# Expert tiles of an embedding, state-space and mixture-of-experts layer: each tile's rows gathered as four quarters and turned by VectorE in 32x32 blocks

## The chip, the cores and the metric

One core of one Trainium2 chip runs the whole program. The metric is device time in microseconds (us) of one execution. The kernel before was timed in three runs: 811.6, 812.12 and 816.64 us, median 812.12.

## The reference

```python
h = one_hot(x) @ embedding                     # 16 sequences of 128 tokens, 256 channels
h = h + mamba(layernorm(h), ...)               # state-space layer, 512 inner channels, 16 states
x2 = layernorm(h).reshape(2048, 256)
probs = softmax(x2 @ router_w.T)               # 8 experts
top_p, top_i = top_k(probs, 2);  top_p = top_p / (top_p.sum(-1) + 1e-8)
for e in range(8):
    u = gelu_tanh(x2 @ w1[e].T + b1[e])        # 256 -> 1024
    output += cw[:, e:e+1] * (u @ w2[e].T + b2[e])   # 1024 -> 256
h = h + output
```

Everything is float32. All inputs are random, and the kernel has to work for any routing of tokens to experts.

## The kernel before

The kernel has a front (embedding, norm, input projections, convolution), a long scan (64 steps of four 128x512 blocks, up to about 460 us in the profile), a short stretch that norms the result, routes each token to two experts and sorts the 4096 pairs of token and expert, and then the experts. Only the last two are touched by the change, apart from the loads of the experts' weights, which SyncE (SP) issues during the scan.

**The sorting.** Pairs are put in order of expert into 39 tiles (`TILES`) of 128 slots, each tile with one expert. `from_t`, `gate_t` and `to_t` (128 x 39) hold for each slot of each tile the row of `x2` to read, its gate and the row of the output to add to; `tile_e` holds each tile's expert. VectorE (DVE) makes them at lines 1269 to 1342, with sums over partitions on TensorE (PE). `lists_ready` (L1275) says that the lists stand.

**A tile i, engine by engine** (buffer k = i mod 2):

- DVE writes the tile's 128 row numbers as integers to `from_u[k]` (`from_index`, L1278).
- GpSimd (POOL) gathers the 128 rows of 1 KB from `expert_in` in HBM to `xt[k]` with one indirect DMA (`load_x`, L571), so that slots lie on partitions.
- PE turns the two 128x128 halves of `xt[k]` through PSUM bank `xturn_ps` (`turn_x`, L1629), and ScalarE (ACT) copies them to `xT` (L848), so that channels lie on partitions. There is one `xT`.
- ACT copies the expert's first weights to `w1_now[k]` (`move_w1`, L853).
- PE multiplies: 32 matmuls of 128 columns to two PSUM banks (`up`, L1637 and L1363: 8 strips of hidden channels, two halves of the channels each).
- DVE adds the bias in PSUM, bank by bank (`bias_up`, L1285), and ACT takes the GELU of each bank to `hid[k]` (L861; `hid` is `hT` or `hact`).
- PE multiplies 16 times 256 columns with the second weights (`down`, L1645 and L1363).
- DVE writes the output rows' numbers to `to_u[k]` (L1294), adds the output bias and multiplies by the gate (`weigh`, L1297 and L1299), and POOL adds the rows to the output in HBM with an indirect DMA that accumulates (`add_y`, L583), which waits for the one before to land.

**The order on each engine** is written out by hand, in loops over two tiles a turn. PE: `up(i+1)`, `turn_x(i+2)`, `down(i)`. DVE: wait until tile i+2 has landed, `from_index(i+3)`, `bias_up(i+1)`, `weigh(i)`. POOL: `load_x(i+3)`, `add_y(i)`. ACT: `move_w1(i+3)`, `gelu(i+2)`, `xT_copy(i+3)`. The matmuls of all parts of the kernel are issued by the helper `mm`, so that all have the line L1363.

**The weights.** `w1_sb` keeps all eight experts' first weights in SBUF: on partition p the rows p and 128+p of the expert's 256x1024 matrix (`load_w1`, L373, one DMA of 1 MB an expert). SP issues six of them during the scan, between the loads of the scan's `c_bc`, and two at its end, ahead of the loads of `b2` and `b1`. Six of the eight second weights (`load_w2`, L376) are loaded once tiles 0 to 3 have landed.

## Time and profile before

| what | value |
|---|---|
| median of the three runs | 812.12 us |
| the profiled execution | 809.83 us |
| its span, first to last instruction | 808.1 us |
| scan and front, up to the last `x2` work | about 475 us |
| routing and sorting, up to `lists_ready` | to 501.5 us |
| experts, tiles 0 to 38 | 502 to 799 us |

The profile is of one execution of the kernel. Its page gives the busy time of each engine; the views of the trace used below are the timeline (instructions by start), the chain of work that ended last, busy time by stretch (windows), and the instructions of one line, with the time their DMAs took to land. "Idle before" an instruction is time in which its engine did nothing, and the name behind the arrow what was found to end it.

### The profile page before, as it was taken

How to read it: one execution, taken by the hardware profiler on the slowest of the kernel's cores; microseconds unless marked ns; L12 is line 12 of the kernel's file. 1: busy time of each engine (PE TensorE's matmuls, PEld its weight loads, DVE VectorE, ACT ScalarE, POOL GpSimd, SP SyncE). 2: the span in 40 equal slices, each digit the busy share in tenths (PEclk: the TensorE clock that was granted, in tenths of full speed). 3: DMA queues.
4: the chain of work that ended last, by engine and by line, in shares of the span. 5: the costliest groups of instructions: out<-in, count | busy, mean ns of one | idle time of the engine just before them, and what ended most of it. 6: DMA issues, size and time to landing. Idle time of an engine off the chain costs nothing.

```text
span 808.1 us, 14840 instructions
## 1 busy us (share of the span) xinstructions
PE 713.0 (88%) x4834; PEld 614.3 (76%) x4835; DVE 531.3 (66%) x877; ACT 549.5 (68%) x834; POOL 486.0 (60%) x308
## 2 busy tenths in 40 slices
PE   2999948887899889988999854999999999999994
PEld 1444436877799788987898744899999999999993
DVE  3796689998999899989999759333333333333331
ACT  1489999999999999999999410544444444544430
POOL 6756408999999999999999601033333333333322
PEclk9999978999999999999999987799999999999998
DMA  5400011111111253125314216174222212222121
GB/s 118 75 2 2 2 41 40 53 53 46 59 46 49 93 168 106 46 88 165 105 46 150 73 54 162 53 215 133 37 39 39 34 31 39 39 39 32 33 32 20
DMA packets 46301, 53.65 MB, mean 66 GB/s; under 512 B 15952, under 2 KB 33808, under 8 KB 46128
## 3 DMA queue, kind: packets, MB, share of 16 engines
q1 hardware_dynamic: 38000, 40.74, 16.3%
q0 software_dynamic: 8256, 12.33, 9.1%
q8 instruction: 26, 0.43, 0.2%
q14 instruction: 19, 0.16, 0.1%
HBM read 43.61 MB, written 9.44 MB: 66 GB/s over the span
## 4 chain that ended last, share of the span: by engine, by line
PE 63%; ACT 21%; DVE 9%; issue 3%; POOL 2%; DMA 1%; POOLq 0%; DVEq 0%; ACTq 0%
PE bank L1363 48%; ACT arena L758 9%; ACT arena L764 9%; PE bank L1457 7%; PE bank L1469 5%; PE bank L1629 1%; DVE arena L1082 1%; DVE arena L966 1%; DVE hT L1082 1%; PE bank L1478 1%; POOL rows_sb L535 1%; ACT arena L749 0%; DVE arena L1266 0%; DMA h_res<-in_embedding,id_u 0%; POOL h_res L455 0%
## 5 line engine op out<-in xcount | busy, mean ns | idle before, releaser
L1082 DVE TENSOR_TENSOR_SCAN arena<-arena,bank 128x512 f32<-128x512 f32 x170 | 198.8, 1204 | 7.0 <-POOL g_own L535 2.5
L758 ACT ACTIVATE arena<-arena 128x512 f32<-128x512 f32 x256 | 182.1, 713 | 5.3 <-PE bank L1457 4.5
L1457 PE MATMUL bank<-ident,arena 128*128 128x128 f32 x1024 | 159.1, 279 | 27.1 <-ACT arena L758 19.3
L764 ACT ACTIVATE arena<-arena 128x508 f32<-128x508 f32 x256 | 180.7, 708 | 0.0
L583 POOL DMA_INDIRECT out<-rows_sb,to_u x39 | 61.9, 1588 | 174.2 <-DVE from_u L1278 81.7
L1457 PEld LDWEIGHTS bank<-ident,arena 128*128 128x128 f32 x1024 | 119.6, 143 | 51.1 <-issue 24.0
L1363 PEld LDWEIGHTS bank<-xT,arena 128*128 128x128 f32 x1248 | 149.4, 196 | 3.6 <-issue 1.7
L1363 PE MATMUL bank<-xT,arena 128*128 128x128 f32 x1248 | 149.9, 280 | 1.1 <-ACT xT L848 1.1
L535 POOL TENSOR_TENSOR rows_sb<-hT,c_bc 128x1024 f32<-128x1024 f32 x43 | 102.1, 2375 | 35.2 <-DVE hT L1082 33.6
L1082 DVE TENSOR_TENSOR_SCAN hT<-arena,bank 128x512 f32<-128x512 f32 x86 | 101.4, 1204 | 5.3 <-PE bank L1457 2.5
L535 POOL TENSOR_TENSOR g_own<-arena,c_bc 128x1024 f32<-128x1024 f32 x43 | 102.1, 2375 | 4.1 <-DVE arena L1082 2.5
L1285 DVE TENSOR_TENSOR bank<-bank,b1T 128x512 f32<-128x512 f32 x78 | 54.6, 699 | 73.6 <-PE bank L1363 73.6
L535 POOL TENSOR_TENSOR arena<-arena,c_bc 128x1024 f32<-128x1024 f32 x42 | 99.7, 2374 | 4.6 <-PE bank L1469 2.5
L853 ACT ACTIVATE arena<-arena 128x2048 f32 x39 | 74.5, 1910 | 30.7 <-SPq L424 22.3
L1297 DVE TENSOR_TENSOR rows_sb<-bank,h_res 128x256 f32<-128x256 f32 x39 | 16.5, 424 | 107.1 <-PE bank L1363 107.1
L1363 PE MATMUL bank<-arena,hT 128*128 x320 | 72.5, 379 | 1.1 <-DVE rows_sb L1299 1.1
L861 ACT ACTIVATE hT<-bank 128x512 f32<-128x512 f32 x40 | 23.9, 597 | 72.6 <-DVE bank L1285 72.6
L861 ACT ACTIVATE hact<-bank 128x512 f32<-128x512 f32 x38 | 22.7, 597 | 71.4 <-DVE bank L1285 71.4
L571 POOL DMA_INDIRECT rows_sb<-expert_in,from_u x39 | 38.8, 995 | 52.7 <-DVE from_u L1278 41.7
L1363 PE MATMUL bank<-arena,hact 128*128 x304 | 68.8, 379 | 0.0
L1363 PE MATMUL bank<-arena 128*128 128x256 f32 (+2 forms) x224 | 59.7, 392 | 9.7 <-DVE arena L1266 9.6
L1363 PEld LDWEIGHTS bank<-arena,hT 128*128 128x128 f32 x320 | 59.2, 190 | 8.7 <-issue 1.5
(213 smaller groups left out, 1004.5 us busy)
## 6 DMA issues: line engine op xcount, KB each, us to landing
c_bc<-c_rows SPq DMA_DIRECT2D x64, 256.0 KB, 3.2
arena<-in_w SPq DMA_DIRECT2D x16, 1024.0 KB, 6.7
expert_in<-hact SPq DMA_DIRECT2D x4, 512.0 KB, 4.4
out<-h_res SPq DMA_DIRECT2D x4, 512.0 KB, 5.2
arena<-in_w_in SPq DMA_DIRECT2D x1, 1024.0 KB, 5.2
h_res<-in_b SPq DMA_DIRECT2D x1, 1024.0 KB, 9.4
rows_sb<-expert_in,from_u POOLq DMA_INDIRECT x39, 2.8
out<-rows_sb,to_u POOLq DMA_INDIRECT x39, 3.8
```

What stands on the lines that cost most here:

```text
L535: nc.gpsimd.tensor_tensor(g_pair[u // 2 % 3], h_pair[u // 2 % 3], bc(c_bc[:, q % CSL, :], 1, 2, GW), ALU.mult).then_inc(s["g_ready"], 2)
L571: nc.gpsimd.indirect_dma_start(out=xt[:, k, :], out_offset=None, in_=x2_dram, in_offset=bass.IndirectOffsetOnAxis(ap=from_u[k][:, :], axis ...
L583: nc.gpsimd.indirect_dma_start(out=sum_dram, out_offset=bass.IndirectOffsetOnAxis(ap=to_u[k][:, :], axis=0), in_=yt[:, k, :], in_offset=No ...
L758: nc.scalar.activation(wT[:, q % WSL, j, :], dtuT[:, j, :], ACT.Copy, scale=bT[:, j, q:q + 1]).then_inc(s["wT_ready"], 1)
L764: nc.scalar.activation(seqs(decay[u % ASL])[:, :, 1:L], seqs(dt_sb[:, g, d, :])[:, :, 1:L], ACT.Exp, scale=a_sb[:, d, n:n + 1]).then_inc(s ...
L853: nc.scalar.activation(w1_now[:, k, :, :], w1_sb[:, bass.ds(e, 1), :, :].rearrange("p a k h -> p (a k) h"), ACT.Copy).then_inc(s["w1_moved ...
L861: nc.scalar.activation(hid[k][:, bass.ts(b, BANK)], up_ps[b][:, :], ACT.Gelu_apprx_tanh).then_inc(s["hid_ready"], 1)
L1082: nc.vector.tensor_tensor_scan(h_buf[u % HSL], decay[u % ASL], dbt_ps[u % DSL][:, :], 0.0, ALU.mult, ALU.add).then_inc(s["scan_ready"], 1)
L1285: nc.vector.tensor_tensor(up_ps[b][:, :].rearrange("p (k t) -> p k t", t=P), up_ps[b][:, :].rearrange("p (k t) -> p k t", t=P), b1T[:, bas ...
L1363: return nc.tensor.matmul(dst, lhsT, rhs, start=first, stop=last)
L1457: ins = nc.tensor.transpose(dbt_ps[u % DSL][:, bass.ts(j, P)], wT[:, q % WSL, j, bass.ts(d, P)], ident[:, :])
L1469: ins = nc.tensor.matmul(y_ps[d][:, bass.ts(j, P)], g_buf[u % GSL][:, bass.ts(j, P)], ident[:, :], start=(n == 0 and j == 0), stop=(n == N ...
```

## The change

- **Gathers.** A tile's rows are gathered as quarters. `x2` in HBM is also seen as 8192 rows of 64 channels (`x2_quarters`), and gather a of a tile (a = 0 to 3) puts into columns 64a to 64a+63 of `xt[k]`, on partition 32b+r, quarter b of the row of slot 32a+r. Each index is 4 x row + b.
- **The index.** `quarter_rows` (128 x 39 x 4) holds these numbers for all tiles. PE spreads `from_t` with four matmuls of 39 columns by `spread` (made from `ident` by POOL after the scan), into PSUM bank 4, and DVE multiplies by 4 and adds b (`strip`). `from_u[k]` is now 128 x 4.
- **The turn.** DVE transposes `xt[k]` in 32x32 blocks straight to `xT[k]` (128 x 256, one instruction); block columns are ordered so that partition 32b+r of half k holds channel 64b+32k+r. PE's two transposes and ACT's copy are gone. `xT` has two buffers.
- **The weights.** `load_w1` stores the rows in that channel order: four DMAs of 32 partitions in place of one of 128.
- **Tile 0** is still gathered as whole rows and turned by PE and ACT, with a DVE copy ahead that puts its channels in the new order (to `yt[0]`). Tile 1's index waits for the spread.
- **Order.** Gathers are issued four tiles ahead of the scatter-add in place of three (`load_x(i+4)`, `add_y(i)`), and wait for DVE's turn of tile i+2 in place of PE's.

```diff
             def load_w1(e):
-                sp.dma_start(w1_sb[:, e, :, :], w1[e].rearrange("(k p) h -> p k h", p=P)).then_inc(e_in[e], 16)
+                for b in range(QS):
+                    sp.dma_start(w1_sb[BLOCK * b:BLOCK * b + BLOCK, e, :, :],
+                                 w1[e][bass.ts(b, QW), :].rearrange("(k r) h -> r k h", r=BLOCK)).then_inc(e_in[e], 16)
...
+            pool.wait_ge(s["g_ready"], U)
+            chain.then(nc.gpsimd.tensor_copy(spread.rearrange("p a (b r) -> p a b r", r=BLOCK),
+                                             bc(ident.rearrange("p (a r) -> p a r", r=BLOCK), 2, QS, QS, BLOCK)))
...
-            def load_x(i, k, turned=True):
+            def load_x(i, k):
                 pool.wait_ge(s["from_ready"], i + 1)
-                if turned:
-                    pool.wait_ge(s["xt_turned"], i - 1)
+                if isinstance(i, int) and i == 2:
+                    pool.wait_ge(s["first_x_ordered"], 1)
+                elif not (isinstance(i, int) and i == 1):
+                    pool.wait_ge(s["xT_ready"], i - 2)
                 past()
-                nc.gpsimd.indirect_dma_start(
-                    out=xt[:, k, :], out_offset=None, in_=x2_dram,
-                    in_offset=bass.IndirectOffsetOnAxis(ap=from_u[k][:, :], axis=0)).then_inc(x_in[k], 16)
+                for a in range(QS):
+                    nc.gpsimd.indirect_dma_start(
+                        out=xt[:, k, bass.ts(a, QW)], out_offset=None, in_=x2_quarters,
+                        in_offset=bass.IndirectOffsetOnAxis(ap=from_u[k][:, a:a + 1], axis=0)).then_inc(x_in[k], 16)
...
-            with pool.Fori(0, (TILES - 5) // 2) as m:
+            with pool.Fori(0, (TILES - 7) // 2) as m:
                 for k in range(2):
-                    load_x(2 * m + k + 4, k)
+                    load_x(2 * m + k + 5, 1 - k)
                     add_y(2 * m + k + 1, 1 - k)
...
             def from_index(i, k):
-                nc.vector.tensor_scalar(from_u[k][:, :], from_t[:, bass.ds(i, 1)], 1.0, None,
-                                        ALU.mult).then_inc(s["from_ready"], 1)
+                nc.vector.tensor_scalar(from_u[k][:, :], quarter_rows[:, bass.ds(i, 1), :].rearrange("p i a -> p (i a)"),
+                                        1.0, None, ALU.mult).then_inc(s["from_ready"], 1)
+
+            def turn_x(k):
+                nc.vector.transpose(xT[k][:, :].rearrange("p (k a r) -> p a k r", k=KC, r=BLOCK),
+                                    xt[:, k, :].rearrange("p (a k r) -> p a k r", k=KC, r=BLOCK)
+                                    ).then_inc(s["xT_ready"], 1)
...
+            first_index()
+            dve.wait_ge(s["spread_set"], 1)
+            dve.wait_ge(s["rows_spread"], 1)
+            chain.then(nc.vector.tensor_scalar(quarter_rows.rearrange("p i a -> p a i"),
+                                               spread_ps[:, 0:QS * TILES].rearrange("p (a i) -> p a i", i=TILES),
+                                               float(QS), strip[:, 0:1], ALU.mult, ALU.add))
...
+            dve.wait_ge(x_in[0], 16)
+            nc.vector.tensor_copy(yt[:, 0, :].rearrange("p (k b r) -> p k b r", k=KC, r=BLOCK),
+                                  xt[:, 0, :].rearrange("p (b k r) -> p k b r", k=KC, r=BLOCK)
+                                  ).then_inc(s["first_x_ordered"], 1)
+            from_index(2, 0)
...
             bias_up(0)
-            dve.wait_ge(x_in[0], 16)
-            from_index(2, 0)
+            dve.wait_ge(x_in[1], 16 * QS)
+            turn_x(1)
+            from_index(3, 1)
...
                 for k in range(2):
                     i = 2 * m + k
-                    dve.wait_ge(x_in[1 - k], 16 * m + 16 + 16 * k)
-                    from_index(i + 3, 1 - k)
+                    dve.wait_ge(x_in[k], 16 * QS * m + (16 + 16 * QS if k == 0 else 32 * QS))
+                    turn_x(k)
+                    from_index(i + 4, k)
                     bias_up(i + 1)
                     weigh(i, k, chain)
...
                 for k in range(2):
                     i = 2 * m + k
                     up(i + 1, 1 - k)
-                    turn_x(i + 2, k, m + 1)
                     down(i, k)
```

How the rows stand on three engines, before and in the changed kernel. First PE, in its loop over the tiles: the second half of `up` and the start of `down` (L1363 is `mm`, L1629 the transposes, L1645 the read of the tile's expert). Before:

```order
L1363 MATMUL bank<-xT,arena 128x128 [waits hid_ready]
L1363 MATMUL bank<-xT,arena 128x128 x7
L1626 ISA
L1629 MATMUL bank<-ident,rows_sb 128x128 [waits xT_ready,xt_in0]
L1629 MATMUL bank<-ident,rows_sb 128x128
L1645 ISA
L1645 TENSOR_LOAD tile_e
L1645 ISA x2
L1647 ISA [waits yt_ready]
```

In the changed kernel, where `mm` has the line 1420 and the read of the expert L1711:

```order
L1420 MATMUL bank<-arena 128x128 [waits hid_ready]
L1420 MATMUL bank<-arena 128x128 x7
L1711 ISA
L1711 TENSOR_LOAD tile_e
L1711 ISA x2
L1713 ISA [waits yt_ready]
L1420 ISA [waits hid_ready]
L1420 MATMUL bank<-arena,hT 128x256
```

The two transposes with their waits are gone, and the read of the expert stands right behind `up`.

POOL, in its loop: one tile's gather and scatter-add. Before:

```order
L567 REGISTER_ALU
L569 REGISTER_ALU [waits from_ready]
L571 DMA rows_sb<-expert_in,from_u 128x256 [waits xt_turned]
L580 REGISTER_ALU [waits yt_ready,to_ready]
L583 DMA out<-rows_sb,to_u 2048x256 [waits yt_added]
```

In the changed kernel, with the gathers at L604 and the scatter-add at L616:

```order
L597 REGISTER_ALU
L601 REGISTER_ALU [waits from_ready]
L604 DMA rows_sb<-expert_in,from_u 128x64 [waits xT_ready]
L604 DMA rows_sb<-expert_in,from_u 128x64 x3
L613 REGISTER_ALU [waits yt_ready,to_ready]
L616 DMA out<-rows_sb,to_u 2048x256 [waits yt_added]
```

Three gathers more stand between two scatter-adds, and the first of four waits for DVE's `xT_ready`.

DVE, from the end of the lists to the first tile's bias. Before:

```order
L1278 TENSOR_SCALAR from_u<-from_t 128x1 [waits h2_ready,dve_chain,x2_stored]
L1278 TENSOR_SCALAR from_u<-from_t 128x1
L1306 TENSOR_SCALAR arena<-arena 128x8
L1307 TENSOR_SCALAR arena<-arena 128x8
L1308 SCALAR_TENSOR_TENSOR arena<-arena,from_t 128x39
L1311 TENSOR_TENSOR arena<-iota_t,arena 128x312 [waits dve_chain]
L1314 TENSOR_TENSOR arena<-arena 128x312 [waits dve_chain]
L1316 TENSOR_REDUCE arena<-arena 128x8 [waits dve_chain]
L1318 TENSOR_SCALAR arena<-arena,token 128x8 [waits dve_chain]
L1320 TENSOR_TENSOR arena<-arena 128x8 [waits dve_chain]
L1323 TENSOR_SCALAR arena<-iota_p,arena 128x128 [waits dve_chain]
L1323 TENSOR_SCALAR arena<-iota_p,arena 128x128 x7
```

In the changed kernel:

```order
L1308 TENSOR_SCALAR from_u<-from_t 128x1 [waits h2_ready,dve_chain,x2_stored]
L1344 TENSOR_SCALAR arena<-bank,strip 128x4x39 [waits rows_spread,spread_set]
L1312 TENSOR_SCALAR from_u<-arena 128x4 [waits dve_chain]
L1351 TENSOR_SCALAR arena<-arena 128x8
L1352 TENSOR_SCALAR arena<-arena 128x8
```

and, some rows on, where tile 0 has landed:

```order
L1365 TENSOR_TENSOR arena<-arena 128x8 [waits dve_chain]
L1368 COPY rows_sb<-rows_sb 128x256 [waits xt_in0,dve_chain]
L1312 TENSOR_SCALAR from_u<-arena 128x4
L1373 TENSOR_SCALAR arena<-iota_p,arena 128x128 x8
L1375 TENSOR_TENSOR arena<-arena,iota_p 128x312
L1321 TENSOR_LOAD tile_e [waits bias_in]
```

The index of tile 1 stands behind a wait for PE, and the eight comparisons (L1323 before, L1373 now) behind the arrival of tile 0.

## Rows read from the trace of the kernel before

**Rows 1.** Windows: busy us (instructions) by engine, clock, DMA share, GB/s.
```profile
700.00:740.00 40.00, 40.00 (x280) 37.75 (x279) 13.79 (x33) 18.23 (x23) 15.50 (x12) 1.00 0.23 35
```

**Rows 2.** Chain that ended last, from 501 us: start, us, what.
```profile
501.55 4.00 issue
505.55 0.67 PE bank L1629 x2
506.24 0.39 ACT xT L848
506.77 8.03 PE bank L1363 x48
514.80 0.29 PE bank L1629 x2
...
515.64 5.39 PE bank L1363 x32
521.03 0.22 PE bank L1629 x2
521.25 7.03 PE bank L1363 x48
...
782.07 10.50 PE bank L1363 x64
```

**Rows 3.** Timeline of one tile: start us, us, engine, line, [idle before].
```profile
706.54 0.36 DVE L1299 TENSOR_SCALAR rows_sb<-rows_sb,gate_t 128x256 f32<-128x256 f32 x1
707.15 0.15 DVE L1278 TENSOR_SCALAR from_u<-from_t 128x1 uint32 x1 [0.26 <-issue]
707.98 1.59 POOL L583 DMA_INDIRECT out<-rows_sb,to_u  x1 [4.38 <-DVE from_u L1278]
708.22 0.70 DVE L1285 TENSOR_TENSOR bank<-bank,b1T 128x512 f32<-128x512 f32 x1 [0.91 <-PE bank L1363]
...
709.87 1.00 POOL L571 DMA_INDIRECT rows_sb<-expert_in,from_u  x1 [0.30 <-issue]
710.28 0.60 ACT L861 ACTIVATE hact<-bank 128x512 f32<-128x512 f32 x1 [0.73 <-DVE bank L1285]
...
712.91 2.28 PE L1363 MATMUL bank<-xT,arena 128*128 128x128 f32 x19
```

**Rows 4.** Timeline of POOL: three of eight gathers in a row, embedding.
```profile
19.10 1.11 POOL L455 DMA_INDIRECT h_res<-in_embedding,id_u  x1 [0.30 <-issue]
20.51 0.94 POOL L455 DMA_INDIRECT h_res<-in_embedding,id_u  x1 [0.30 <-issue]
...
26.78 0.95 POOL L455 DMA_INDIRECT h_res<-in_embedding,id_u  x1 [0.30 <-issue]
```

**Rows 5.** The line L571, gathers of tiles: ns min/median/max, and landing.
```profile
L571 POOL DMA_INDIRECT rows_sb<-expert_in,from_u x39: 947/996/1117, 502.6 to 775.1; - x39
...
DMA to landing us min/median/max: 2.6/2.8/5.5
```

**Rows 6.** Timeline, start of the experts.
```profile
502.60 1.12 POOL L571 DMA_INDIRECT rows_sb<-expert_in,from_u  x1 [29.48 <-DVE from_u L1278]
...
504.16 1.71 DVE L1323 TENSOR_SCALAR arena<-iota_p,arena 128x128 f32<-128x128 f32 x8
...
513.27 0.70 DVE L1285 TENSOR_TENSOR bank<-bank,b1T 128x512 f32<-128x512 f32 x1 [1.89 <-PE bank L1363]
```

**Rows 7.** Timeline: a gather beside four DVE instructions from SBUF to SBUF.
```profile
32.98 1.06 POOL L455 DMA_INDIRECT h_res<-in_embedding,id_u  x1 [0.29 <-issue]
33.02 1.42 DVE L947 TENSOR_SCALAR hact<-h_res,mv_in,rstd_in 128x256 f32<-128x256 f32 x4
34.34 0.95 POOL L455 DMA_INDIRECT h_res<-in_embedding,id_u  x1 [0.30 <-issue]
```

**Rows 8.** Timeline of SP: the last loads ahead of the experts.
```profile
483.69 0.89 SPq L373 DMA_DIRECT2D arena<-in_w  x2
484.62 0.47 SPq L411 DMA_DIRECT2D h_res<-in_b  x1
485.13 0.68 SPq L413 DMA_DIRECT2D b1T<-in_b  x1
```

**Rows 9.** The line L413, the load of b1: landing.
```profile
DMA to landing us min/median/max: 13.4/13.4/13.4
```

**Rows 10.** Windows at the start of the experts, columns as in rows 1.
```profile
516.00:518.00 2.00, 2.00 (x11) 2.00 (x11) 0.85 (x5) 1.73 (x1) 0.00 (x0) 0.50 0.23 66
```

More of the change, by code:

```diff
@@ L1344, in _ @@
             dve.sem_inc(s["spares_ready"], 1)
-            with dve.Fori(0, (TILES - 3) // 2) as m:
+            with dve.Fori(0, (TILES - 5) // 2) as m:
                 chain.enter(m, 2)
@@ L1348, in _ @@
                     i = 2 * m + k
-                    dve.wait_ge(x_in[1 - k], 16 * m + 16 + 16 * k)
-                    from_index(i + 3, 1 - k)
+                    dve.wait_ge(x_in[k], 16 * QS * m + (16 + 16 * QS if k == 0 else 32 * QS))
+                    turn_x(k)
+                    from_index(i + 4, k)
                     bias_up(i + 1)
                     weigh(i, k, chain)
-                chain.leave((TILES - 3) // 2)
-            for i in range(TILES - 3, TILES):
+                chain.leave((TILES - 5) // 2)
+            for i in range(TILES - 5, TILES):
+                if i + 2 < TILES:
+                    dve.wait_ge(x_in[i % 2], 16 * QS * (i // 2) + (16 + 16 * QS if i % 2 == 0 else 32 * QS))
+                    turn_x(i % 2)
+                if i + 4 < TILES:
+                    from_index(i + 4, i % 2)
                 if i + 1 < TILES:
```

93 lines of the change are left out of this document (60 added, 33 removed).

## The prediction

> **What bounds the kernel now.** The change touches the experts, so I read first how much each engine works there. The windows show PE busy for all 40.00 us of a stretch in which VectorE has 13.79, ScalarE 18.23 and POOL 15.50 us [rows 1], at a granted clock of 1.00. Busy time of PE is no proof by itself, so I read the chain next. From 521.25 us on it never leaves PE: 7.03 us of matmuls (32 of `up`, 16 of `down`), 0.22 us for two transposes, and so on, until 782.07 us [rows 2]. From 521.25 to 782.07 are 36 tiles, (782.07 - 521.25) / 36 = 7.245 us each, which is 7.03 + 0.22 (their sum before rounding). Nothing else is waited for. What the timeline of one tile adds is how far the others are from being late: DVE stands idle 0.91 us before its first bias, and the GELU of the second bank ends at 710.28 + 0.60 = 710.88 us while PE comes back to the banks at 712.91, 2.0 us later [rows 3]. POOL sits idle 4.38 us in each tile [rows 3].
>
> **What is removed.** PE's transposes, 0.22 us a tile, in a stretch where PE alone sets the pace. Tiles 2 to 38 have theirs in this stretch: 37 x 0.22 = 8.1 us. Could PE use this time for something hidden, such as the read of the tile's expert, which now stands directly behind `up`? No: at the end of the program the kernel before already runs `down`, `up`, `down` without a transpose between the last two, and its 64 matmuls take 10.50 us [rows 2]. A tile's 48 take 7.03 by the same rows; 64 are 16 more of the `down` kind, about 3.45 us (7.03 + 3.45 = 10.48). No gap opens there. ScalarE's copy of 0.39 us a tile goes too, worth nothing: ScalarE isn't waited for.
>
> **What is added on POOL.** Three more indirect DMAs a tile. The trace has no gather of 256-byte pieces. It has gathers of the same 128 indices with 1 KB rows, and what POOL spends is the making of the descriptors, whose number is the same for a quarter. Eight such gathers in a row start 1.25 us apart: 0.95 us each and 0.30 us between, with one of 1.11 us the longest behind another gather [rows 4]. Behind a scatter-add a gather takes 1.00 us after a gap of 0.30, and the scatter-add 1.59 [rows 3]; the gap ahead of it, when it doesn't wait, I take as 0.30 too. So POOL's turn is 0.30 + 1.59 + 0.30 + 1.00 + 3 x (0.30 + 0.95) = 6.94 us. PE's turn becomes 7.03. POOL thus goes from half idle to 99% of the pace, and still fits by 0.09 us. Below nothing extra the cost can't go; the upper bound is four gathers at 1.11: 1.89 + 4 x 1.41 = 7.53 us a tile. I take 6.94, since six of the eight took 0.95.
>
> POOL also has a cushion. The scatter-add of a tile starts 1.1 us after `weigh` ends (706.90 to 707.98) [rows 3]; the four gathers behind it are issued 6.94 - 0.30 us after that start, and land some 1.8 us after the end of their issue (2.8 from the start of one of 1.0) [rows 5]. That is 1.1 + 6.64 + 1.8 = 9.5 us after `weigh`, and DVE wants them two tiles on, at 14.1. So about 4.5 us of lag can build up before a tile is late. If it is gone, DVE waits at its turn, and behind it stand the next tile's two biases, for which GELU and then PE wait.
>
> **What is added on DVE.** One transpose of 128x256 a tile. No row shows one. Below: 0.36 us, a scaling of as many elements from SBUF to SBUF; above: 0.70, an instruction of twice as many [rows 3]. I take 0.4. It lies between `weigh` and `from_index`, at 707.15, where the idle 0.91 us before the first bias follows; even 0.70 fits there, and behind it are the 2.0 us of cover on the banks. `from_index` writes four columns in place of one, at most a few hundredths more than 0.15 us. Cost nothing.
>
> **The start of the experts.** Tile 0: the gather starts at 502.60 as before and PE's transposes at 505.55 [rows 6, 2]. DVE's copy of 128x256 comes in between, 0.36 us by the scaling above plus about 0.1 us of handing over: +0.5 us. Before that DVE waits for PE's spread (four small matmuls, some 1 us), which shifts the lists' chain from 501.8 to about 503; it would end near 505.4, where the rows land. The eight comparisons, 1.71 us [rows 6], now follow the copy; PE wants them only behind `up(0)`, 6 us later. Tile 1: its four gathers wait for the spread, start behind the first at about 504.0, end at 509.0 and land by 510.8. DVE turns it behind the bias of tile 0, 513.27 + 0.70 + 0.5 = 514.5 us, to about 514.9. PE ends `up(0)` and the counts at 514.80 + 0.5 = 515.3 and goes straight on, where before it had a gap to 515.64 for the transposes and the copy [rows 2]: -0.8 us. Tile 2's quarters are issued by 514.0, landed by 516, and turned at about 517.7; PE wants them near 524. Tile 3 is landed at about 521, as before, so the second weights start as before. Net of the start: -0.3 us.
>
> **The loads of w1.** SP issues 24 more DMAs in all. One costs about 0.45 us (0.89 for two) [rows 8]; behind a load in the scan the next `c_bc` is due some 4 us later, so 1.4 us more is hidden. At the end of the scan b2 and b1 are issued 2.7 us later. b1 lands 13.4 us after 485.13 [rows 8, 9], at 498.5, and the queues were full all the time, so the bytes count and not the issue; the first gather comes at 502.60 [rows 6]. There are 4.1 us of room. Cost nothing. The spread's table is made by POOL after the scan, where it sits idle for 29.48 us [rows 6].
>
> A rule speaks against this edit. The Trainium skill, page SBUF — State Buffer, section Door 1: The DMA port swizzle, says that bandwidth depends on how many of the 16 ports the partitions reach, and by its table 32 partitions reach 8. An estimate by that rule is a doubled time for each w1 load; no row here shows a load of 32 partitions with rows of 4 KB.
>
> **The sum** against the profiled span of 808.1 us: -8.1 for the transposes, -0.3 for the start, so -8.4, to 799.7. The profiled execution took 809.83, and the median of the runs is 812.12; taken from that median, 803.7 us. On this kernel a change under about 1% (8.1 us) can hardly be told from none, and this one lies just at that bound.
>
> **Rivals.**
>
> A. POOL becomes the bound, and costs more than the transposes did. The turn is then that of the upper bound, 7.53 us: 35 tiles' loads (4 to 38) x 0.50 = 17.5 us, less the cushion of 4.5, is 13.0 lost against 8.4 won: 812.12 + 4.6 = 816.7 us. It decides from a start-to-start time of a gather of (7.03 + (8.4 + 4.5) / 35 - 1.89) / 4 = 1.38 us; at 1.50 it is 829. For: one row of 1.11 + 0.30 = 1.41, and a first gather of 1.12 after idle time [rows 4, 6]. Against: the others of the row, at 1.25. Chance 0.12.
>
> B. DVE and POOL get in each other's way. Today the scaling of 0.36 us runs while POOL is idle; with POOL issuing nearly always it falls into a gather. If POOL stands still for it, its turn is 6.94 + 0.36 = 7.30: 35 x 0.27 = 9.5, less 4.5, is 5.0 lost: 808.7 us. For: the gather beside four such instructions took 1.06, against 0.95 for the next. Against: 1.42 us of them cost it only 0.11 [rows 7]. The Trainium skill, page SBUF — State Buffer, section Who interferes with whom, says that a DVE instruction in a two-port mode and GpSimd exclude each other for its whole length, and counts fp32 scaling from SBUF to SBUF among those that can. By that rule B is what happens. Chance 0.16.
>
> C. The w1 loads take twice as long. Two of 1 MB take about 6 us of the 13.4, so b1 lands at 504.5 and the first gather's rows about 2 us late: 805.7 us. The scan doesn't notice, as nothing there waits for weights. Chance 0.05.
>
> D. PE's clock. After the counts, with their one-column matmuls, and the gap, PE ran at the half level (0.50, that is 1.2 GHz) in the stretch from 516 to 518 us [rows 10], and the 32 matmuls of `up(1)` took 5.39 us [rows 2] against some 3.6. With the gap gone this stretch may stay at 1.00: -1.7 more, 802.0 us. Chance 0.14.
>
> The forecast, 802.4 to 805.2 around 803.7, has the remaining 0.53.
>
> **How the numbers follow.** The range of 800.5 to 811.0 takes in the forecast, B, C and D, with a little for D together with a cheaper tile 0, and leaves out A and the tail of B: 0.15 or so. Faster by over 1% means below 804.0: D's 0.14, and of the forecast's 0.53 some 0.63, together 0.47. Slower by over 1% means above 820.2: two thirds of A, as its price grows quickly with the gather's, 0.08. The rest, 0.45, is within 1%.
>
> **What would show it.** In the profile of the changed kernel: the period of a tile on PE, 7.03 us if right and POOL's turn if A or B; gathers at 0.95 to 1.00 us and 0.30 apart, with POOL busy about 5.4 us of 7; the transpose at about 0.4 us; no PE idle before `up`; tile 0's `up` at about 507.3 and tile 1's at 515.3; b1 landed by 499 to 500. The prediction is wrong if a gather of quarters costs more than one of rows, or if quarters take over 4 us longer to land than rows do, since DVE then waits for them ahead of every bias.

## The result, and the profile after

| | before | after |
|---|---|---|
| median of the runs | 812.37 us (4 runs, 811.6 to 816.64) | 802.19 us (4 runs, 800.7 to 803.82) |
| the profiled execution | 809.83 us | 800.81 us |
| its span | 808.1 us | 799.1 us |

The ratio of after to before is 0.986, with a 95% interval of 0.983 to 0.989. The forecast was 803.7 us, with a band of 802.4 to 805.2 inside a range of 800.5 to 811.0. The result lies inside the range and 0.2 us below the band. Direction and rough size hold, and of the steps the one that carries the forecast holds too. But two things that it did not put in the sum made the time in the profile 3 us shorter, and a later start of the experts hid 2.45 us of that again.

The windows of the kernel after, columns as in [rows 1]:

```profile
700.00:740.00 40.00, 40.00 (x280) 37.81 (x279) 16.78 (x41) 17.04 (x17) 31.16 (x30) 1.00 0.25 38
```

PE is still busy for all 40 us. POOL went from 15.50 to 31.16 us: it used to sit idle more than half of the time, and now it makes descriptors nearly always. DVE has 3 us more (six transposes of 0.45), and none of it shows in the time. The chain of the kernel after, from tile 0's turn on (start, us, what):

```profile
508.32 0.30 DVE rows_sb L1368
...
508.67 0.70 PE bank L1691 x2
...
509.92 275.12 PE bank L1420 x1872
```

Where [rows 2] had 7.03 us of matmuls and 0.22 us of transposes in turn, one unbroken piece of 1872 matmuls now runs for 275 us. That is the change's whole gain in the steady part. One tile in the timeline after (start, us, engine, line, idle before), to be read beside [rows 3]:

```profile
697.14 1.63 POOL L616 DMA_INDIRECT out<-rows_sb,to_u  x1 [0.30 <-issue]
...
699.07 0.99 POOL L604 DMA_INDIRECT rows_sb<-expert_in,from_u  x1 [0.30 <-issue]
...
701.41 0.35 DVE L1338 TENSOR_SCALAR rows_sb<-rows_sb,gate_t 128x256 f32<-128x256 f32 x1
701.62 0.96 POOL L604 DMA_INDIRECT rows_sb<-expert_in,from_u  x1 [0.30 <-issue]
701.91 0.45 DVE L1316 STREAM_TRANSPOSE xT<-rows_sb 128x256 f32<-128x256 f32 x1
702.28 0.29 DVE L1312 TENSOR_SCALAR from_u<-arena 128x4 uint32 x1
...
704.14 1.62 POOL L616 DMA_INDIRECT out<-rows_sb,to_u  x1 [0.30 <-issue]
704.42 0.70 DVE L1324 TENSOR_TENSOR bank<-bank,b1T 128x512 f32<-128x512 f32 x1 [0.57 <-PE bank L1420]
705.16 0.60 ACT L894 ACTIVATE hact<-bank 128x512 f32<-128x512 f32 x1 [0.67 <-DVE bank L1324]
...
707.57 2.62 PE L1420 MATMUL bank<-xT,arena 128*128 128x128 f32 x22
```

POOL goes round in 704.14 - 697.14 = 7.00 us, against 7.03 on PE, and each of its gaps is the 0.30 us of issuing that it has even when nothing is waited for. The scatter-add starts 2.4 us after `weigh` ends (701.76 to 704.14), where it started 1.1 us after it before. The GELU of the second bank ends at 705.76, still 1.8 us ahead of PE's return to the banks. The costs of single instructions, from the lines L604 (the quarters) and L1316 (the turn), min/median/max in ns:

```profile
L604 POOL DMA_INDIRECT rows_sb<-expert_in,from_u x152: 940/949/1177, 506.9 to 766.1; - x152
```

```profile
L1316 DVE STREAM_TRANSPOSE xT<-rows_sb x19: 425/445/446, 520.3 to 771.8; 128x256 f32<-128x256 f32 x19
```

**The difference in four stretches.** The cuts are the first gather of the experts (502.60 and 505.05 us), the start of tile 0's `down` (521.09 and 521.42), and the start of tile 38's `down` (793.67 and 786.14).

| stretch | before | after | difference |
|---|---|---|---|
| start to first gather | 502.60 | 505.05 | +2.45 |
| to tile 0's `down` | 18.49 | 16.37 | -2.12 |
| to tile 38's `down` | 272.58 | 264.72 | -7.86 |
| to the end | 14.4 | 12.9 | -1.5 |

(Starts are taken from the timeline. The chain of [rows 2] puts the start of `down` 0.16 us later, at 521.25.) The third row is the removed transposes: 36 pairs of 0.218 us. The second holds one pair more, and three things at the start, seen in the timeline after:

```profile
505.05 1.12 POOL L592 DMA_INDIRECT rows_sb<-expert_in,from_u  x1 [28.14 <-DVE from_u L1308]
...
508.12 0.17 DVE L1365 TENSOR_TENSOR arena<-arena 128x8 f32<-128x8 f32 x1
508.32 0.29 DVE L1368 COPY rows_sb<-rows_sb 128x256 f32<-128x256 f32 x1
...
509.92 6.30 PE L1420 MATMUL bank<-xT,arena 128*128 128x128 f32 x32 [0.56 <-ACT xT L881]
...
517.77 3.82 PE L1420 MATMUL bank<-arena 128*128 128x128 f32 x32
```

`up` of tile 0 starts 4.87 us after the first gather, against 4.17 before: +0.70. `up` of tile 1 starts 12.72 us after it, against 13.04: so the gap ahead of it gave back 1.0, net -0.3. And `up` of tile 1, 5.39 us before, has 3.82 in this row, because the granted clock is at full speed. Before, the first 2 us of this `up` fall into the window of [rows 10], with a granted clock of 0.50. The window that holds them in the kernel after:

```profile
518.00:520.00 2.00, 2.00 (x20) 2.00 (x20) 1.81 (x6) 1.72 (x1) 1.42 (x2) 1.00 0.00 0
```

The 0.50 of [rows 10] is 1.00 here, and it is 1.00 in the windows beside it: the half-clock stretch over tile 1 is gone (3.82 is the length of a row whose last end is modelled; from start to the next `down` it is 3.65).

The first row, +2.45, and the last, -1.5, belong to no step of the prediction. The experiments below take them up. Because the first gather moves by itself from run to run, the measure used for each of them, beside the median, is the time from the first gather to the end of the span: 305.5 us before, 294.0 after.

### The profile page after: what moved, and what is told of

Same layout as the page of the kernel before. It is cut to its first block, busy times and chain, and to the rows that moved or that the text cites. A ratio compares the mean times of both kernels' runs of the same rounds, so it can differ in the third digit from the quotient of the medians.

```text
span 799.1 us, 14749 instructions
## 1 busy us (share of the span) xinstructions
PE 705.4 (88%) x4766; PEld 607.0 (76%) x4767; DVE 547.0 (68%) x917; ACT 539.2 (67%) x796; POOL 596.9 (75%) x427
## 4 chain that ended last, share of the span: by engine, by line
PE 64%; ACT 20%; DVE 9%; issue 3%; POOL 2%; DMA 1%; POOLq 0%; DVEq 0%; ACTq 0%
PE bank L1420 50%; ACT arena L791 9%; ACT arena L797 9%; PE bank L1514 7%; PE bank L1526 6%; DVE arena L1112 1%; DVE arena L996 1%; POOL rows_sb L550 1%; DVE hT L1112 1%; POOL arena L566 1%; PE bank L1535 1%; DMA h_res<-in_embedding,id_u 0%; POOL h_res L470 0%; ACT arena L782 0%; ACT arena L812 0%
## 5 line engine op out<-in xcount | busy, mean ns | idle before, releaser
L604 POOL DMA_INDIRECT rows_sb<-expert_in,from_u x152 | 146.3, 962 | 47.8 <-issue 39.9
L1420 PE MATMUL bank<-arena 128*128 128x128 f32 (+3 forms) x832 | 130.9, 307 | 9.9 <-DVE arena L1296 9.9
L1420 PEld LDWEIGHTS bank<-arena 128*128 128x128 f32 x832 | 106.4, 195 | 18.0 <-DVE arena L1296 10.1
L616 POOL DMA_INDIRECT out<-rows_sb,to_u x39 | 63.2, 1621 | 29.8 <-DVE rows_sb L1338 12.6
L1420 PEld LDWEIGHTS bank<-xT,arena 128*128 128x128 f32 x640 | 77.0, 198 | 1.9 <-issue 0.9
L1420 PE MATMUL bank<-xT,arena 128*128 128x128 f32 x640 | 77.3, 281 | 0.6 <-ACT xT L881 0.6
```

Source lines behind the costliest of these rows:

```text
L604: nc.gpsimd.indirect_dma_start(out=xt[:, k, bass.ts(a, QW)], out_offset=None, in_=x2_quarters, in_offset=bass.IndirectOffsetOnAxis(ap=from ...
L616: nc.gpsimd.indirect_dma_start(out=sum_dram, out_offset=bass.IndirectOffsetOnAxis(ap=to_u[k][:, :], axis=0), in_=yt[:, k, :], in_offset=No ...
L1420: return nc.tensor.matmul(dst, lhsT, rhs, start=first, stop=last)
```

## The experiments

**The changed kernel again**, three rounds and later five.

> The changed kernel once more, unchanged. Its four executions so far lie in two groups, 800.7 and 803.7 us. Theory T: whether PE's clock falls to 0.50 a second time, just when tile 1 is multiplied (516 to 519 us), differs between executions, is worth 1.7 to 2 us, and is most of the distance between the groups. T expects this profile's time to go with that stretch: near 800.8 with none, 802.5 to 803.8 with one. Rival: the groups differ ahead of the experts, and then the time at which the experts' lists stand (504.0 us in the first profile) moves with the total, by about 3 us.

> The changed kernel, unchanged, as the base of this group. Both theories: 802 us (800.7 to 803.9), ratio to the kernel before 0.984 to 0.989; first gather to the last `down` 284 us, and about 294 us from the first gather to the end, wherever the half-clock stretches in the code ahead of the experts put the first gather (502.6 to 508.3 us so far).

Measured: 802.44 us (ratio 0.984, 0.979 to 0.989) and 801.59 us (0.986, 0.982 to 0.989). The time from the first gather to the end is 293.9 and 294.0 us, so the experts repeat to 0.1 us. The first gather itself stood at 508.14 and 506.36 us, where it was 505.05 in the first profile. The steady part is solid. What lies ahead of it is not, by up to 3 us from one execution to the next. The windows of the first 140 us show where this comes from. PE's mean granted clock there is 0.94 in the three profiles whose first gather stands at 502.6 to 503.2 us, 0.93 in the two at 505.1 and 506.0, and 0.91 in the nine at 506.4 to 508.3. What makes it differ between executions stays open.

**The transposes put back.** Two transposes of `ident` per tile, to the bank they used to write, with nobody waiting for them (the edit also puts them into tile 36, written out behind the loop):

```diff
+            def idle_turn():
+                for c in range(KC):
+                    nc.tensor.transpose(xturn_ps[:, bass.ts(c, P)], ident[:, :], ident[:, :])
+
...
+                    idle_turn()
```

> The changed kernel, with two transposes of the identity put back on PE between up and down of tiles 0 to 36, to a bank nobody reads; they wait for nothing. Theory T (PE alone sets the pace, and the transposes were 0.214 us of each tile's 7.245): a tile takes 7.245 us again, and the time is 37 x 0.214 = 7.9 us above the changed kernel, 810 us. Rival (the gain came from the start of the experts and from waits, not from PE's slots): under 3 us above it.

Measured: 809.2 us over 9 runs, ratio 0.9947 (0.992 to 0.997), and 302.0 us from the first gather to the end, 8.1 more than after_again. The chain of this kernel:

```profile
532.03 7.03 PE bank L1420 x48
539.06 0.22 PE bank L1722 x2
539.28 7.03 PE bank L1420 x48
```

The period is 7.245 us again. The removed work on PE is worth 8.1 us, and it is paid by its length; no wait hung on it.

**One gather a tile.** The rows come whole, with one DMA, and DVE still turns the tile, which leaves out the order of channels that the weights want. The index and the waits are changed to match:

```diff
-                for a in range(QS):
-                    nc.gpsimd.indirect_dma_start(
-                        out=xt[:, k, bass.ts(a, QW)], out_offset=None, in_=x2_quarters,
-                        in_offset=bass.IndirectOffsetOnAxis(ap=from_u[k][:, a:a + 1], axis=0)).then_inc(x_in[k], 16)
+                nc.gpsimd.indirect_dma_start(
+                    out=xt[:, k, :], out_offset=None, in_=x2_dram,
+                    in_offset=bass.IndirectOffsetOnAxis(ap=from_u[k][:, 0:1], axis=0)).then_inc(x_in[k], 16)
```

> The changed kernel with one gather of whole 1 KB rows a tile in place of four of quarters; DVE still turns the tile in blocks, so that the rows are not in the order that the weights want and the output is not the reference's. POOL's turn falls from 6.94 to about 2.9 us. Theory T (POOL fits beside PE's 7.03 us and costs nothing): the same time as the changed kernel within 0.5 us, but for tile 0 and 1. Rival (POOL at 99% of the pace already holds DVE or PE up here and there, or many small DMAs cost something elsewhere): 2 us or more faster.

Measured: 804.47 us, ratio 0.987 (0.982 to 0.992). POOL in the timeline of this kernel:

```profile
704.25 1.59 POOL L615 DMA_INDIRECT out<-rows_sb,to_u  x1 [4.15 <-DVE from_u L1311]
706.13 0.99 POOL L603 DMA_INDIRECT rows_sb<-expert_in,from_u  x1 [0.30 <-issue]
```

POOL is idle for 4.15 us a tile again, and PE's period is 7.027 us as before the edit. An emptier POOL buys nothing in the steady part: the three added gathers are fully hidden there. From the first gather to the end it took 295.7 us, 1.6 more than after_five, and 1.5 of that lies behind the last scatter-add's start: 8.9 us from there to the end of the span, against 7.4 in the kernel after. The kernel before and e9_before_filled, too, need 8.8 to 8.9 us there, and the eleven profiles of kernels with four gathers a tile 7.3 to 7.7. So the -1.5 us of the table's last row goes with the number of gathers a tile, and not with the transposes, which e1_turns_back has back at 7.6 us. No record in the traces shows what POOL does in that time, so the mechanism stays open.

**w1 in one DMA an expert**, as before the change, with the channels no longer in the order that the turn wants:

```diff
-                for b in range(QS):
-                    sp.dma_start(w1_sb[BLOCK * b:BLOCK * b + BLOCK, e, :, :],
-                                 w1[e][bass.ts(b, QW), :].rearrange("(k r) h -> r k h", r=BLOCK)).then_inc(e_in[e], 16)
+                sp.dma_start(w1_sb[:, e, :, :], w1[e].rearrange("(k p) h -> p k h", p=P)).then_inc(e_in[e], 16)
```

> The changed kernel with each expert's first weights loaded by one DMA over 128 partitions, as before the change; the channels then don't match the turned rows, and the output is not the reference's. Theory T (the loads lie beside the scan and the routing): the same time within 0.5 us; only the load of b1 lands earlier than in the changed kernel, where it took 15.0 us and landed at 505.3, after the first gather had been issued at 505.05. Rival (the four partial loads hold up the scan's c_bc or the first gather): 1 to 3 us faster, with the scan or tile 0 earlier.

Measured: 799.87 us, ratio 0.983 (0.979 to 0.987), and 293.8 us from the first gather to the end against 294.0. The median is some 2 us lower, and its profile has the first gather at 503.1 us, 1.95 earlier than the kernel after. But that lead is there before any of these loads is issued: the store to `expert_in` ahead of them starts at 270.90 and 273.01 us, and from it to the first gather it takes 232.2 and 232.0 us. So this run gives the four loads no price that can be told from zero. What did change is the landing of b1, the last load ahead of the experts. The line L428 of the kernel after:

```profile
L428 SPq DMA_DIRECT2D b1T<-in_b x1: 435/435/435, 490.3 to 490.3; - x1
...
DMA to landing us min/median/max: 15.0/15.0/15.0
```

Here it is 13.4 us again from 485.65 us, as in [rows 9]. With whole loads b1 lands at 499.0 us, 4.1 us ahead of the first gather, as in the kernel before. With quarter loads it lands at 505.3, 0.3 us behind the gather's start. The room of 4.1 us that the prediction counted on was used up, without costing anything yet. The windows of the last loads, before and after, tell why (the last three numbers are PE's granted clock, the share of the DMA engines' time that is busy, and GB/s):

```profile
487.00:492.00 5.00, 0.36 (x2) 0.36 (x2) 4.72 (x16) 0.00 (x0) 0.00 (x0) 0.50 1.03 427
```

```profile
489.00:497.00 8.00, 2.88 (x13) 2.88 (x14) 7.69 (x31) 0.00 (x0) 0.00 (x0) 0.50 1.05 215
```

The DMA engines are full both times, and with quarter loads they move half as much. From 498 to 500 us, when the load of b2 over 128 partitions is reached, it is 365 GB/s again.

**POOL made longer.** A memset behind the four gathers of each tile from tile 4 on, ahead of the scatter-add, of 128x256 and of 128x768:

```diff
+                    chain.then(nc.gpsimd.memset(c_bc[:, 0:1, 0:256], 0.0))
```

```diff
+                    chain.then(nc.gpsimd.memset(c_bc[:, 0:2, 0:384], 0.0))
```

> The changed kernel with a small memset (128x256) on POOL behind the four gathers of each tile from 4 on, about 0.25 to 0.3 us, written to memory nobody reads. In the changed kernel POOL issues without a pause, 6.99 to 7.01 us a tile, and PE takes 7.03. Theory T (POOL is within a hair of the bound, and a cushion of 3 to 4.5 us stands between it and PE): POOL's turn becomes about 7.27, the period of the late tiles too, and the time rises by 35 x 0.24 = 8.4 less the cushion, 4 to 5.5 us. Rival (more slack than I see, the pad hides in POOL's gaps of 0.30 us): no change.

> As the small pad, with a memset three times as long (128x768, about 0.75 us). Theory T: POOL's turn becomes about 7.75, all tiles but the first few take that long, and the time rises by 35 x 0.72 = 25 less the same cushion, 21 us. The two pads together give the cushion: it is where the line through them meets zero. Rival (the pad hides in the gaps): under 16 us. If the forecast's rival A (a gather that costs 0.16 us more than four at 0.95) had been true, the time would lie between these two.

Measured: the small one 804.21 us (2 runs, ratio 0.989, 0.987 to 0.991) and 294.4 us from the first gather to the end; the large one 815.97 us (5 runs, 1.003, 1.000 to 1.006) and 309.1 us. With the small one POOL's turn is 7.20 us, longer than PE's, and yet PE keeps its 7.027: 35 turns x 0.18 = 6.2 us of lag build up, and the last `down` starts 280.7 us after the first gather as in after_again. The expected 4 to 5.5 us did not come. DVE's waits in this kernel for the odd half of the buffers, from 528 us on (us in total, times, longest; the other half has 9.5, 7 and 2.6):

```profile
DVE xT L1322 <- DMA rows_sb<-expert_in,from_u: 10.5, 8, 2.7
```

DVE stood up to 2.7 us waiting for quarters, and PE did not notice. Only the last scatter-add starts 0.5 us later, as the last five stand behind each other's landing. With the large one the turn is 7.62, and the chain of waits is complete. Timeline of that kernel:

```profile
744.91 1.64 POOL L620 DMA_INDIRECT out<-rows_sb,to_u  x1 [0.17 <-POOL c_bc L610]
745.52 0.45 DVE L1322 STREAM_TRANSPOSE xT<-rows_sb 128x256 f32<-128x256 f32 x1 [3.13 <-DMA rows_sb<-expert_in,from_u]
...
746.64 1.30 DVE L1330 TENSOR_TENSOR bank<-bank,b1T 128x512 f32<-128x512 f32 x2 [0.62 <-issue]
...
747.38 1.20 ACT L900 ACTIVATE hact<-bank 128x512 f32<-128x512 f32 x2 [4.39 <-DVE bank L1330]
...
748.03 3.84 PE L1426 MATMUL bank<-xT,arena 128*128 128x128 f32 x32 [0.40 <-ACT hact L900]
```

The quarters are late by 3.13 us for DVE's turn, the biases stand behind it, GELU behind them, and PE waits 0.40 us for GELU. This is the prediction's rival A, made by hand. The last tile's `down` starts 13.5 us later than in after_again, counted from the first gather. POOL's excess is 35 x (7.62 - 7.03) = 20.6 us, so the cushion ahead of PE is 20.6 - 13.5 = 7.1 us. The time itself is 15.2 us longer: POOL's lag also reaches the end past PE, through the last scatter-adds, which again start one landing after the other. For the time the two pads give a cushion of 6.2 - 0.5 = 5.7 and 20.6 - 15.2 = 5.4 us.

**DVE made longer.** Two more block transposes a tile, behind the turn:

```diff
+            def idle_turns():
+                for _ in range(2):
+                    chain.then(nc.vector.transpose(c_bc[:, 1, 0:KC * P].rearrange("p (k a r) -> p a k r", k=KC, r=BLOCK),
+                                                   ident[:, :].unsqueeze(1).broadcast_to([P, KC, P]).rearrange("p k (a r) -> p a k r", r=BLOCK)))
+                    chain.settle()
```

> The changed kernel with two more block transposes of 128x256 on DVE behind the true one, in the loop over tiles 0 to 33, to memory nobody reads, some 0.95 us a tile. In the changed kernel 0.47 us is idle ahead of the first bias, and the GELU of the second bank ends about 2 us before PE comes back. Theory T (DVE's turn is hidden, with room for more): the first bias comes about 0.5 us later and the time stays within 0.5 us. Rival (DVE's turn holds the biases and through them PE, or DVE's traffic slows POOL's gathers, which have no slack): 34 x 0.5 = 17 us less a few, at least 5 us slower.

Measured: 804.28 us, ratio 0.987 (0.983 to 0.990), and 293.9 us from the first gather to the end: nothing. DVE in the timeline:

```profile
704.84 0.45 DVE L1316 STREAM_TRANSPOSE xT<-rows_sb 128x256 f32<-128x256 f32 x1
705.21 0.88 DVE L1322 STREAM_TRANSPOSE c_bc<-ident 128x256 f32<-128x256 f32 x2
...
707.23 1.30 DVE L1330 TENSOR_TENSOR bank<-bank,b1T 128x512 f32<-128x512 f32 x2 [0.77 <-PE bank L1427]
```

Three turns a tile fit as well as one; the bias behind them still waits for PE. Its 804.28 us, like the 804.21 of the small memset, comes with a late first gather (508.3 and 507.8 us).

**PE kept busy ahead of tile 0.** 28 identity transposes while PE would wait for tile 0's rows, three rounds and later five:

```diff
+            for _ in range(28):
+                nc.tensor.transpose(rank_ps[:, 0:P], ident[:, :], ident[:, :])
```

> The changed kernel with 28 transposes of the identity on PE between the spread and the turn of tile 0, where PE idles for 3.5 us, to a bank nobody reads any more. In the changed kernel PE's clock is at 0.50 from 508.4 to 515.2 us, and the 32 matmuls of tile 0 take 6.3 us where they take 3.6 at 1.00. Theory T (the clock falls because PE idled before): the stretch is gone and tile 0's up takes 3.6 us, 2.5 us faster in all, if DVE's bias and the weights' move keep up; ScalarE's table load for the GELU ends at 513.3, 3.4 us after up starts, so it may take 0.5 to 1 us of that back. Rival (the clock falls whatever PE does then): no change, or 0.3 us slower as tile 0 waits for the added work.

> 28 identity transposes on TensorE ahead of tile 0's turn, as in e7_warm, with more rounds. T (the half-clock stretch 508.4 to 515.2 us, over tile 0's first layer, costs 2.6 us and nothing else follows from it): 291.3 us from the first gather to the end, tile 0's first layer 3.8 us for 6.3, and a median 2 to 3 us under after_five (799 to 800). Rival (the gain of e7_warm was the front's luck): within 1 us of after_five, or a half-clock stretch that turns up somewhere later in the experts.

Measured: 799.94 us (ratio 0.983, 0.979 to 0.986) and 796.27 us (0.982, 0.978 to 0.985); 291.3 and 291.6 us from the first gather to the end, some 2.5 less than the kernel after. PE in the timeline of e10_warm_five:

```profile
503.08 3.25 PE L1722 MATMUL bank<-ident 128*128 128x128 f32 x28
506.79 0.44 PE L1691 MATMUL bank<-ident,rows_sb 128*128 128x128 f32 x2 [0.46 <-DVE rows_sb L1368]
507.79 3.81 PE L1420 MATMUL bank<-xT,arena 128*128 128x128 f32 x32 [0.56 <-ACT xT L881]
```

`up` of tile 0 takes 3.81 us for 6.30, and no half-clock stretch follows until the last tile is done. This is the lowest median of the study. In its own group the medians lie 5.3 us apart, but each set of six runs is spread over 5 us; its fastest run is 2.7 us under the fastest of after_five (796.06 and 798.72) and its slowest 2.6 under the slowest (801.53 and 804.1), which agrees with the 2.5 of the profiles. The rest of the distance between the medians is the luck of the first gather, which stood at 503.15 us in this profile and at 506.36 in that of after_five.

**The same, with a second bank for the last `down`.** In the kernel after PE waits 1.1 us for DVE to read tile 37's sums. The two tiles of a turn now use one bank each, and the waits on them are shifted by one tile:

```diff
-        up_ps, xturn_ps, down_ps = psum[0:2], psum[6], psum[7]
+        up_ps, xturn_ps, down_ps = psum[0:2], psum[6], [psum[7], psum[3]]
```

> e10_warm_five with a second PSUM bank for the second layer's sums of the last pair of tiles, so that the last tile's second layer no longer waits for VectorE to read the tile ahead of it (1.1 us in the trace of after). T: the last scatter starts 1.1 us sooner, 290.2 us from the first gather to the end, median 1 us under e10_warm_five. Rival (the scatter of the tile ahead, or the semaphores of the last transfers, hold the end): nothing gained, 291.3 us.

Measured: 799.32 us (0.983, 0.979 to 0.986), and 291.1 us from the first gather to the end, 0.4 less than e10_warm_five. The end of the chain in e8_warm_two_downs:

```profile
786.80 3.85 DMA out<-rows_sb,to_u
...
791.39 1.78 POOLq L108
```

PE no longer waits, but the last scatter-add now waits for the one ahead of it to land (3.85 us), and starts at 791.61, 283.9 us after the first gather in both kernels. The rival was right: the gain turned into another wait at once. The 0.4 us lie behind that start (7.3 us to the end for 7.6), within what the profiles with four gathers differ by.

**The kernel before, with its gap filled.** Six identity transposes behind the turn of tile 1, where PE stood idle ahead of tile 1's `up`. Of the 0.84 us that the expectation calls idle, the timeline of the kernel before gives 0.56 as idle and the rest as the turn itself:

```profile
515.64 5.39 PE L1363 MATMUL bank<-xT,arena 128*128 128x128 f32 x32 [0.56 <-ACT xT L848]
```

```diff
+            for _ in range(6):
+                nc.tensor.transpose(rank_ps[:, 0:P], ident[:, :], ident[:, :])
```

> The kernel before with six identity transposes of 128x128 on TensorE between the turn of tile 1 and its first layer, in the 0.84 us in which it stood idle before the second half-clock stretch (515.5 to 518.9 us) began. T (that stretch hangs on the idle TensorE ahead of it): the stretch is gone, tile 1's first layer takes 3.6 to 3.8 us for 5.39, and first gather to end is 1.6 us less than in the kernel before (305.5), so some 303.9. Rival (the stretch came from elsewhere, or comes and goes by itself): it stands, and the time from first gather to end is unchanged or 0.3 us more, by the transposes that spill over the gap.

Measured: 812.88 us over 8 runs, ratio 0.998 (0.996 to 1.001). PE in its timeline:

```profile
520.40 0.82 PE L1662 MATMUL bank<-ident 128*128 128x128 f32 x6
521.12 3.83 PE L1363 MATMUL bank<-xT,arena 128*128 128x128 f32 x32
```

and the window that covers the start of this `up`:

```profile
520.00:522.00 2.00, 2.00 (x18) 1.86 (x18) 1.54 (x5) 1.16 (x3) 0.94 (x1) 1.00 0.04 10
```

The granted clock stays at 1.00, `up` of tile 1 takes 3.83 us for 5.39, and tile 0's `down` starts 16.89 us after the first gather instead of 18.49: -1.6, as expected. Of this 0.6 us went again between tiles 3 and 6, where the chain has pieces of 7.12 and 7.29 us for 7.03 and 0.20 of issue between them, which I did not trace further. So 304.5 us were left from the first gather to the end, 1.0 less than before and not the 1.6 expected. And the run shows one thing more: up to the first gather this program is the kernel before, instruction for instruction, and its first gather starts at 508.12 us, 5.5 later than in the profile of before. All of it is there at the first store to `expert_in` (275.89 and 270.39 us), and the mean granted clock over the first 140 us is 0.91 against 0.94.

## Why the prediction came out right, and where it did not

**The transposes (right).** Predicted -8.1 us as 37 x 0.22. The table has 36 pairs in -7.86, and one more at 0.22 ahead of tile 0's `down`: -8.08. e1_turns_back gives 8.1 back when only they return.

**POOL's turn (right, with its cushion mis-sized).** Predicted 6.94 us. Measured 6.96 to 7.00 in most tiles up to 700 us and 7.02 to 7.03 behind that, the quarters at 0.94 to 1.00 us and 0.30 apart. It runs at over 99% of PE's pace and is hidden, which e2_one_gather shows by emptying it. The cushion was put at 4.5 us. Measured it is 7.1 ahead of PE and 5.4 to 5.7 for the time. The step that failed is what follows "if it is gone, DVE waits at its turn": that alone costs nothing. Behind the turn lie DVE's own idle time (0.5 us) and the cover on the banks (1.8 us). With the small pad DVE waited up to 2.7 us and PE not at all, with the large one some 3.1 us and PE 0.2 to 0.5. So a gather must be about 2.7 us late for DVE before PE feels it. That the prediction's 4.5 and these 2.7 add up to about 7.1 is partly chance, as POOL's scatter-add starts 2.4 us behind `weigh` and not the 1.1 that the 4.5 was counted from. The path past PE, over the last scatter-adds, was not in the prediction.

**DVE's transpose (right).** Predicted 0.4, measured 0.445 us. e6_three_turns shows room for two more.

**Rival B (it happened, at a fraction of its price).** The prediction let POOL stand still for the whole scaling, 0.36 us a tile. POOL's turn is a few hundredths shorter than PE's for most of the run, so the scaling (L1338) moves slowly across the gather from tile to tile, and the timeline of the kernel after shows both ways of meeting. Four pairs:

```profile
609.64 0.95 POOL L604 DMA_INDIRECT rows_sb<-expert_in,from_u  x1 [0.31 <-issue]
610.07 0.35 DVE L1338 TENSOR_SCALAR rows_sb<-rows_sb,gate_t 128x256 f32<-128x256 f32 x1
...
616.62 0.95 POOL L604 DMA_INDIRECT rows_sb<-expert_in,from_u  x1 [0.30 <-issue]
617.09 0.60 DVE L1338 TENSOR_SCALAR rows_sb<-rows_sb,gate_t 128x256 f32<-128x256 f32 x1
...
644.52 0.95 POOL L604 DMA_INDIRECT rows_sb<-expert_in,from_u  x1 [0.30 <-issue]
645.20 0.40 DVE L1338 TENSOR_SCALAR rows_sb<-rows_sb,gate_t 128x256 f32<-128x256 f32 x1
...
708.44 0.35 DVE L1338 TENSOR_SCALAR rows_sb<-rows_sb,gate_t 128x256 f32<-128x256 f32 x1
708.61 1.00 POOL L604 DMA_INDIRECT rows_sb<-expert_in,from_u  x1 [0.30 <-issue]
```

A scaling that starts up to 0.43 us after the gather takes its 0.35 us. In the five tiles in which it starts 0.47 to 0.68 us after it, it ends 1.06 to 1.08 us after the gather's start each time, and so takes 0.60 down to 0.40 us: it is held. From 0.74 us on it takes 0.35 again. Where the scaling is first and still has about 0.18 us to run, the gather takes up to 1.00 us for 0.94 to 0.95. In the kernel before, where no scaling meets a gather, all 39 take 0.35 to 0.36 us. The Trainium skill, page SBUF — State Buffer, section Who interferes with whom, says that such a DVE instruction and GpSimd shut each other out. The trace agrees in that each is held by the other, but not for the length of the whole gather: what POOL loses is at most 0.06 us a tile, not 0.36. From about 700 us on the two have settled, with the gather stretched by 0.03 to 0.06 us, POOL's turn at PE's 7.03 and its scatter-add 2.37 to 2.38 us behind `weigh` until the last gathers. That it is the stretch which keeps POOL there is my reading; no run takes it away alone. None of it reached PE.

**The start (right in sum, off in a term).** Predicted: tile 0 +0.5, tile 1 another -0.8, net -0.3. Measured: +0.70, then -1.0, net -0.3. The +0.70 is longer because the copy to the new order starts right behind DVE's own chain of list instructions, without idle time between (508.12 and 508.32 us in the rows above). That chain began behind PE's spread and ended 3.2 us after the first gather, where the prediction had it end after 2.8, together with the landing of the rows.

**PE's clock (a rival that came on top).** Rival D had a chance of 0.14 and -1.7 us. It happened: `up` of tile 1 went from 5.39 to some 3.65 to 3.8, worth 1.6. e9_before_filled shows its cause as the prediction gave it: with the idle 0.56 us filled in the kernel before, the stretch is gone there too. The prediction's fault was to treat it as an alternative to the forecast when its own step, "PE goes straight on", had already removed the gap it hangs on. It belonged in the sum, since the two conditions are one.

**The loads of w1 (right on cost, wrong on the way).** b1 was said to land at 499 to 500 us. It landed at 505.3, or 4.4 us later measured from the first gather. That "the bytes count and not the issue" was right, but the rate was taken as unchanged, and it halved: 427 GB/s before, 215 after, with the DMA engines full in both. This is the doubled time by the port rule (the Trainium skill, page SBUF — State Buffer, section Door 1: The DMA port swizzle), and the trace agrees. By estimate from these two rates the 2.1 MB of the last two experts take 4.9 us before and 9.8 after, which covers the 4.4 us. So the condition of rival C came true, and its price was not paid: nothing waited, as the first bias reads b1 only at 513.8, and tile 0's `up` starts 4.87 us after the first gather with whole and with quarter loads. e3_w1_whole puts the time of the experts within 0.2 us.

**What was in no step.** The end is 1.5 us shorter; it goes with four gathers a tile in place of one (e2_one_gather), by a mechanism that stays open. The part ahead of the first gather was 2.45 us longer in the profile. That is the scatter of executions, which goes with the clock granted in the first 140 us: the first gather stood between 502.6 and 508.3 us over the profiles of this study, and at 508.1 in e9_before_filled, where all code ahead of it is that of the kernel before. Without that offset the profile would have shown -11.5 and not -9.0 us; the median of five rounds (812.99 to 801.59) shows -11.4.

So the forecast of 803.7 was too high by 1.5 us, from a sum of -8.4 that should have been -8.4 - 1.6 - 1.5 = -11.5, and in the profile the chance offset ahead of the experts made it look closer than it was. That the result still lies in the range owes something to its width: 803.7 without rival D and without the shorter end was the wrong sum.

## What to carry to other kernels

Work that can leave the one engine that sets the pace is worth exactly its length there, even when it more than doubles the load of an engine that was half idle; what must be checked is the new engine's turn against the pace, with the cushion counted through every engine between a late transfer and the bound one, and once more along the path that ends the program. Here 0.56 us of idle time ahead of a block of matmuls cost 1.6 us through the clock, and filling it with dummy transposes cost nothing. A second engine's work can be lengthened by a neighbour only in some tiles, as the two drift past each other: look at minimum and maximum of a line, and not only at one tile. When some part of a program wanders from run to run by more than the effect, measure from an event behind that part.

## What the runs showed of the hardware

- An indirect gather of 128 indices costs POOL the same for 256-byte pieces as for 1 KB rows: median 0.949 us over 152 of them, against 0.94 and 0.95 in [rows 4], with 0.30 us between two.
- A gather on POOL and an fp32 scaling of 128x256 on DVE hold each other for a part of the gather: the scaling took up to 0.60 us for 0.35, the gather up to 1.00 for 0.95.
- Loads from HBM to 32 partitions each moved 215 GB/s, and loads to 128 partitions 427 GB/s, with the DMA engines busy all the time in both.
- A block transpose by DVE of 128x256 fp32, SBUF to SBUF, takes 0.445 us, 0.09 us more than a scaling of as many elements (0.354).
- PE's granted clock fell to 0.50 for 3.4 to 6.8 us at a time after PE had stood idle (3.5 us ahead of tile 0) or after sixteen one-column matmuls, two transposes and 0.56 us of idle time (tile 1). Keeping PE busy in the gap removed the stretch both times: 6.30 to 3.81 us, and 5.39 to 3.83.
- Scatter-adds that wait for each other started 4.4 to 4.8 us apart: 3.5 to 3.9 us until one has landed, and about 1 until the next starts.
